# Expert stage's head reordered, key-projection inputs fetched there, values' maximum taken from absolute values, last key tile in a buffer of its own

**Trace summary.** One profiled execution on the slowest core, in us unless ns is written; L12 is line 12 of the kernel. 1 busy time (PEld: TensorE's weight loads), 2 busy tenths in 40 slices (PEclk: granted clock), 3 DMA queues, 4 the chain that ended last, 5 costly groups with the idle time before them and its releaser, 6 DMA issues. The chain is left out here.

```text
span 727.8 us, 12676 instructions
## 1 busy us (share of the span) xinstructions
PE 625.3 (86%) x4703; PEld 412.0 (57%) x4703; DVE 487.0 (67%) x768; ACT 381.1 (52%) x739; POOL 329.2 (45%) x261
## 2 busy tenths in 40 slices
PE   3867999987699899999966588889888879889996
PEld 1433455444577677788752355555555566667774
DVE  3358999973543333689988699999999944423221
ACT  2147865523121122366646699999999932222221
POOL 1039999982111120135631888888798920000000
PEclk9989999997699999999995698876888859999999
DMA  8927300004066862144444688988879539700000
GB/s 347 334 72 290 117 0 1 0 0 136 1 191 190 235 195 66 31 123 145 138 137 146 128 159 158 167 139 168 155 152 152 111 60 402 295 2 0 0 0 15
DMA packets 97418, 93.85 MB, mean 129 GB/s; under 512 B 70480, under 2 KB 88080, under 8 KB 93200
## 3 DMA queue, kind: packets, MB, share of 16 engines
q1 hardware_dynamic: 84752, 86.72, 44.0%
q10 hardware_dynamic: 12608, 6.36, 3.0%
HBM read 69.66 MB, written 6.62 MB: 105 GB/s over the span
## 5 line engine op out<-in xcount | busy, mean ns | idle before, releaser
L1865 DVE TENSOR_REDUCE d_nmax<-d_psum 128x1 f32<-128x1024 f32 x128 | 152.2, 1213 | 5.0 <-PE d_psum L2020 4.7
L2020 PE MATMUL d_psum<-kst,qT 96*128 96x512 bf16 x256 | 98.2, 481 | 30.7 <-ACT d_e L1961 14.0
L426 POOL TENSOR_TENSOR b_h<-b_h,b_cb 128x1024 f32<-128x1024 f32 x32 | 87.6, 2738 | 6.8 <-DVE b_h L476 6.3
L1961 ACT ACTIVATE d_e<-d_psum,d_nmax 128x1024 f32<-128x1024 f32 x64 | 71.3, 1118 | 15.6 <-DVE d_nmax L1865 14.8
L1845 POOL TENSOR_SCALAR d_rounded<-w_early,d_lift 128x1024 f16<-128x1024 f32 x62 | 70.2, 1132 | 17.9 <-ACT d_lift L1965 13.7
L1845 POOL TENSOR_SCALAR d_rounded<-d_e,d_lift 128x1024 f16<-128x1024 f32 x64 | 71.9, 1123 | 13.7 <-issue 7.5
L476 DVE TENSOR_TENSOR_SCAN b_h<-b_dA,b_psum 128x1024 f32<-128x1024 f32 x32 | 73.1, 2286 | 2.5 <-ACT b_dA L531 2.0
L1961 ACT ACTIVATE w_early<-d_psum,d_nmax 128x1024 f32<-128x1024 f32 x64 | 71.3, 1119 | 1.4 <-DVE d_nmax L1865 1.4
L531 ACT ACTIVATE b_dA<-b_dtT,b_A 128x248 f32<-128x248 f32 x128 | 53.7, 490 | 33.1 <-DVE b_h L476 28.1
L1631 PE MATMUL k_psum<-k_wkv,k_ctxT 128*128 128x256 f32 x256 | 64.1, 381 | 1.4 <-PEq L809 1.4
L2047 PEld LDWEIGHTS d_psum<-d_ident_f,d_rounded 128*128 128x128 f16 x512 | 46.2, 125 | 33.0 <-issue 23.2
(11 more groups left out here) (397 smaller groups left out, 1179.1 us busy)
## 6 DMA issues: line engine op xcount, KB each, us to landing
kst<-kT_scratch SPq DMA_DIRECT2D x84, 128.0 KB, 2.8
w<-in_w SPq DMA_DIRECT2D x8, 1088.0 KB, 19.6
b_cb<-c_scratch SPq DMA_DIRECT2D x4, 2048.0 KB, 7.2
w_early<-in_w0gu SPq DMA_DIRECT2D x8, 768.0 KB, 5.2
w_late<-in_w0gu SPq DMA_DIRECT2D x8, 768.0 KB, 5.4
kT_scratch<-k_kT ACTq DMA_DIRECT2D x16, 384.0 KB, 2.7
a_ctxT<-in_ctxT SPq DMA_DIRECT2D x2, 2048.0 KB, 11.7
a_ctx<-in_ctx SPq DMA_DIRECT2D x2, 2048.0 KB, 20.2
```

Source lines behind the costliest of these rows:

```text
L426: nc.gpsimd.tensor_tensor(hv, hv, cv, ALU.mult).then_inc(hc_ready, 1)
L1865: nc.vector.tensor_reduce(nm[:, t, m:m + 1, f:f + 1], quarter(m, j).unsqueeze(1), AX.X, ALU.max, negate=True).then_inc(nm_ready, 1)
L1961: nc.scalar.activation(e[j].unsqueeze(1), quarter(m, j).unsqueeze(1), ACT.Exp, bias=nm[:, t, m:m + 1, f], accum_out=zp[:, t, m:m + 1, f]). ...
L2020: last = nc.tensor.matmul(quarter(m, j)[:, b * 512:(b + 1) * 512], qT[0:QROWS, m:m + 1, t * P:(t + 1) * P], kst[m % 2][0:QROWS, at:at + 51 ...
```

**Starting point.**

| what | before |
|---|---|
| median of 3 runs | 723.83 us (721.99 to 726.32) |
| profiled execution | 729.57 us, span 727.8 us |
| busy share of the span | PE 86%, DVE 67%, ACT 52%, POOL 45% |
| 178 to 186 us (top-k): busy | DVE 6.18 of 8.00 us, PE 2.23, granted clock 0.79 |
| 186 to 196 us (first gathers): busy | PE 7.75 of 10.00 us, granted clock 0.50 |
| 196 to 293 us (expert loop): busy | PE 94.34 of 97.00 us, granted clock 0.98 |
| 321 to 345 us (key steps): busy | DVE 23.02 of 24.00 us, ACT 16.75, PE 24.00 |
| 345 to 358 us (key steps): busy | DVE 12.55 of 13.00 us, ACT 7.88, PE 12.96 |
| 387 to 406 us (first head): busy | DVE 11.79 of 19.00 us, ACT 11.22, PE 10.40, POOL 7.17 |
| keys' first reduction (line 1468), steps 4, 5 and 15, start | 318.13, 324.83 and 374.11 us |

**Task.**

```python
# layer 0, experts: 64 experts, 6 of them per token, 256 tokens
scores = sigmoid(x @ gate_w)
topk_ids = grouped_topk(scores + bias)          # 4 of 8 groups, then 6 of 64
topk_w = scores[topk_ids] / sum * 2.5
y = routed_moe(x, topk_w, topk_ids)             # silu(gate) * up, down, per expert
out = y + (silu(x @ ws_gate) * (x @ ws_up)) @ ws_down
# layer 1, cross-attention: 16 heads of 16, 4096 keys
q = fq_sym(x @ Wq + bq, per token and head)     # fq_sym: scale by max|.|/127, round, scale back
k, v = cond @ Wkv + bkv
k = fq_sym(k, per key and head)
v = fq_sym(v, axis=keys)                        # needs max|v| over all 4096 keys, per column
attn = fq_unsigned(softmax(q @ k.T))
out = (attn @ v) @ Wp + bp
```

**Patch.** In the expert stage, TensorE's warming matmuls go from 14 to 5; ScalarE loads the sigmoid table early and takes the scores ahead of the copy of the normed tokens; VectorE starts on the routing without the shared expert's product, which comes behind the first one-hot matrix; the weights of the chosen experts come behind the second; the shared expert's transposes and down projection go into the first turns of the loop. The inputs of the key projection are fetched at the head and no longer in the loop. In the key stage ScalarE writes each tile of values a second time as absolute values, and VectorE takes running maxima of them; query parts are spread by ScalarE, and their rests are formed by GpSimd. The reduction across partitions goes to the end of this stage, and its scale to the start of the next. The last key tile has a third buffer, from which the first two heads' rows are loaded straight, not through DRAM. One turned tile's copy goes from VectorE to ScalarE.

```diff
 # expert stage, sync
                 for s in range(2, 4):
                     load_experts0(sp, g, d, s, s)
+                load_kv_inputs(sp, d, g)
...
-                    if grp == KV_LOADS_AT:
-                        load_kv_inputs(sp, d, g)
 # vector
-                dve.wait_ge(shared_silu_ready, 1)
-                nc.vector.tensor_tensor(shared_a[:, :, :], shared_silu[:, :, :],
...
-                route0(nc, step, r, sel_ready, w_ready)
+                route0(nc, step, r, sel_ready)
...
                 choose(0)
+                dve.wait_ge(shared_silu_ready, 1)
+                nc.vector.tensor_tensor(shared_a[:, :, :], shared_silu[:, :, :],
...
                 choose(1)
+                weigh0(nc, step, r, w_ready)
 # scalar
                 ln.scalar(act)
+                act.preload_act_table(ACT.Sigmoid)
...
+                act.wait_ge(logits_done, 1)
+                nc.scalar.activation(r.scores[:, :, :], logits_psum, ACT.Sigmoid).then_inc(scores_ready, 1)
                 act.wait_ge(xn_ready, 1)
                 nc.scalar.activation(xp[0][:, :, :], xn[:, :, :], ACT.Copy).then_inc(part_ready, 1)
-                act.wait_ge(logits_done, 1)
-                nc.scalar.activation(r.scores[:, :, :], logits_psum, ACT.Sigmoid).then_inc(scores_ready, 1)
 # tensor
-                keep_warm(nc, g, ps[:, 7, :], 14)
+                keep_warm(nc, g, ps[:, 7, :], 5)
...
                     if it < NGRP:
                         gather(it)
+                    if it == 0:
+                        turn_shared()
                     if 1 <= it <= NGRP:
                         gate_up(it - 1)
+                    if it == 1:
+                        down_shared()
 # key stage, vector
                 def values_so_far(m):
-                    if m in V_CHUNKS:
-                        dve.wait_ge(v_read, V_CHUNKS[m][1])
-                        values_max(nc, step, v, vam[:, :] if m == 4 else vstep[:, :], V_CHUNKS[m])
-                        if m > 4:
-                            step(nc.vector.tensor_tensor(vam[:, :], vam[:, :], vstep[:, :], ALU.max))
+                    dve.wait_ge(va_ready, m + 1)
+                    if m > 3:
+                        dve.wait_ge(vrun_ready, m // 2 - 1)
+                    before = va[0] if m == 3 else vrun
+                    nc.vector.tensor_tensor(vrun[:, :, :], before[:, :, :], va[m // 2 % 2][:, :, :], ALU.max).then_inc(vrun_ready, 1)
...
                 for m in range(STEPS):
                     quantize_keys(m)
-                    values_so_far(m)
                     queries(m)
+                    if m >= 4 and m % 2 == 0:
+                        values_so_far(m - 1)
...
-                copy_turned(LAST - 2)
+                values_so_far(LAST)
+                dve.wait_ge(vrun_ready, STEPS // 2 - 1)
+                step(nc.vector.tensor_tensor(vrun[:, 0:KPS, :], vrun[:, 0:KPS, :], vrun[:, KPS:, :], ALU.max))
+                copy_turned(LAST - 1)
...
-                copy_turned(LAST - 1)
+                nc.vector.tensor_tensor(vam[:, :], vrun[:, 0, :], vrun[:, 1, :], ALU.max).then_inc(vam_ready, 1)
                 copy_turned(LAST)
 # gpsimd
+                pool.wait_ge(vam_ready, 1)
+                nc.gpsimd.partition_all_reduce(g["vall"][:, :], vam[:, :], P, RMAX).then_inc(g["vall_ready"], 1)
+                pool.wait_ge(g["vall_ready"], 1)
 # scalar
                 def copy_values(m):
                     act.wait_ge(v_psum, m + 1)
-                    nc.scalar.activation(v[:, m * KPS:(m + 1) * KPS, :], psum_kv(m, 1), ACT.Copy).then_inc(v_read, 1)
+                    nc.scalar.activation(v[:, m * KPS:(m + 1) * KPS, :], psum_kv(m, 1), ACT.Copy).then_inc(v_copied, 1)
+                    if m >= 4 and m % 2 == 0:
+                        act.wait_ge(vrun_ready, m // 2 - 2 if m > 4 else 1)
+                    nc.scalar.activation(va[m // 2 % 2][:, m % 2 * KPS:(m % 2 + 1) * KPS, :], psum_kv(m, 1),
+                                         ACT.Abs).then_inc(va_ready, 1)
...
+                    if m in (7, 9, 11):
+                        query_part((m - 7) // 2)
 # attention stage, sync (scalar likewise)
-                for s in range(2):
-                    sp.wait_ge(g["kT_stored"][s], STEPS // 2 * 16)
+                last_keys(sp, g["kT_last"], kst[0], k_in[0], 0, range(TAKEN, len(PRODUCTS)))
+                sp.wait_ge(g["kT_stored"][0], STEPS // 2 * 16)
+                sp.wait_ge(g["kT_stored"][1], (STEPS // 2 - 1) * 16)
 # gpsimd
-                pool.wait_ge(vam_ready, 1)
-                nc.gpsimd.partition_all_reduce(vall[:, :], g["vam"][:, :], P, RMAX).then_inc(vall_ready, 1)
 # vector
-                values_max(nc, step, g["v"], vlast[:, :], (V_CHUNKS[14][1], STEPS))
-                nc.vector.tensor_tensor(g["vam"][:, :], g["vam"][:, :], vlast[:, :], ALU.max).then_inc(vam_ready, 1)
...
-                        if m == 0 and j == 5:
-                            value_scale()
...
+                value_scale()
                 rounds(vector_head)
```

More of the change, by code:

```diff
@@ L676 @@
 WDN0 = GRP * D
-KV_LOADS_AT = 9
 BIAS_AT = 11
@@ L685, in load_experts0, with route0 @@
     sp.dma_start(g["w0"][s][0:F0, WGU0:SLOT0], d["w0dn"][grp]).then_inc(g["w0_in"][s], 16)
-def route0(nc, step, r, sem_sel, sem_w):
+def route0(nc, step, r, sem_sel):
     step(nc.vector.tensor_tensor(r.ext[:, :, 0:E0], r.scores[:, :, :],
@@ L711, in route0, with weigh0 @@
     step(nc.vector.tensor_scalar(r.pos[:, :, :], r.sel[:, :, :], -FAR, FAR, ALU.mult, ALU.add))
+def weigh0(nc, step, r, sem_w):
     step(nc.vector.tensor_tensor(r.w[:, :, :], r.sel[:, :, :], r.scores[:, :, :], ALU.mult))
@@ L900, in _ @@
                 choose(0)
+                dve.wait_ge(shared_silu_ready, 1)
+                nc.vector.tensor_tensor(shared_a[:, :, :], shared_silu[:, :, :],
+                                        ps[:, GU, 0:TC * GU0].rearrange("p (t f) -> p t f", t=TC)[:, :, F0:], ALU.mult)\
+                  .then_inc(shared_a_ready, 1)
                 choose(1)
+                weigh0(nc, step, r, w_ready)
                 for it in range(NGRP + 4):
@@ L967, in _ @@
                         keep_gathered(it)
+                    if it == 0:
+                        act.wait_ge(shared_aT_done, 1)
+                        nc.scalar.activation(shared_aT[:, :, :], at_psum, ACT.Copy).then_inc(shared_aT_ready, 1)
                     if 1 <= it <= NGRP:
@@ L1000, in _ @@
                 last.then_inc(shared_done, 1)
[L1001 to L1007, removed]
                 pe.wait_ge(sel_ready, 1)
@@ L1015, in _, with turn_shared, down_shared @@
                 pe.wait_ge(pos_ready, 1)
+                def turn_shared():
+                    pe.wait_ge(shared_a_ready, 1)
+                    for t in range(TC):
+                        last = nc.tensor.transpose(at_psum[:, t, :], shared_a[:, t, :], ident[:, :])
+                    last.then_inc(shared_aT_done, 1)
+                def down_shared():
+                    pe.wait_ge(shared_aT_ready, 1)
+                    for t in range(TC):
+                        nc.tensor.matmul(acc[t], shared_aT[:, t, :], down_s, start=False, stop=False, skip_group_check=True)
                 def gather(grp):
@@ L1306, in layer1_memory @@
     g["v"] = sb("v", [P, NKC, D])
-    g["vam"] = sb("v_absmax", [P, D])
     g["qs"] = sb("qs", [P, TC, H, 100], BF16)
-    g["kT_stored"] = [sem(f"kT_stored{s}") for s in range(2)]
+    g["kT_stored"] = [sem(f"kT_stored{s}") for s in range(3)]
     g["w_inT"] = sb("w_inT", [P, KC, 2 * INNER])
@@ L1336, in kv_inputs @@
     g["bias_ready"] = sem("k_bias_ready")
+    g["vall"] = sb("v_absmax", [P, D])
+    g["vall_ready"] = sem("v_absmax_ready")
+    g["kT_last"] = sb("k_kT_last", [P, K_PARTS * KC, KPS * P], BF16)
     g["k_early"] = [sem(f"k_early{s}") for s in range(2)]
@@ L1359, in load_keys, with last_keys @@
              .then_inc(done, 16)
+def last_keys(queue, src, dst, done, head, rows=range(len(PRODUCTS))):
+    for j in rows:
+        queue.dma_start(dst[j:QROWS:len(PRODUCTS), LAST_KEYS], src[head * HD:(head + 1) * HD, PRODUCTS[j][1] * KC, :])\
+             .then_inc(done, 16)
 def turn_queries(nc, g, flatb, heads):
@@ L1372 @@
 EARLY = slice(0, EARLY_STEPS * KPS * P)
[L1373 to L1380, removed]
+LATE = slice(EARLY_STEPS * KPS * P, NK - KPS * P)
+LAST_KEYS = slice(NK - KPS * P, NK)
 def kv_stage(nc, d, g):
@@ L1389, in kv_stage @@
         wkv, wq, bq, cT, bias_rows = g["wkv"], g["wq"], g["bq"], g["ctxT"], g["bias_rows"]
-        v, vam, qs = g["v"], g["vam"], g["qs"]
-        vstep = sb("k_v_step_max", [P, D])
+        v, qs = g["v"], g["qs"]
+        va = [sb(f"k_v_abs{s}", [P, 2 * KPS, D]) for s in range(2)]
+        vrun = sb("k_v_running_max", [P, 2 * KPS, D])
+        vam = sb("k_v_own_max", [P, D])
         ki = sb("k_ki", [P, KPS, D], I16)
@@ L1395, in kv_stage @@
         parts = [sb(f"k_parts{s}", [P, K_PARTS, KPS, D], BF16) for s in range(2)]
```

(95 more changed lines are left out.)

8 lines of the change are left out of this document (removed).

**Predicted.** Bounds: a serial chain in the expert head, VectorE with TensorE close behind in the key steps, the cross-partition reduction delaying the first head's rounding. Sum: 723.8 - 4.5 - 5 - 3.5 = about 711 us, range 705 to 718.

**Outcome.** Faster: a run takes 1.1% less time than it did.

The changed kernel takes 715.38 us (median of 4 runs, 715.06 to 716.55) against 724.13 us (median of 4, 721.99 to 726.32): ratio 0.9887, 95% interval 0.985 to 0.9924. Single runs of the kernel before lay between 715.0 and 730.4 us. The profiled execution took 715.68 us, its span is 713.6 us. The two profiled executions lie 13.9 us apart, more than the medians, because the profiled one of before was 5.4 us above its median; the scan stage, which the change does not touch, alone took 135.2 us in it and 133.3 us after. So the traces are read stage by stage. A stage runs from its first norm to the next stage's first instruction on VectorE; "to the positions" is the start of the sum with the counts, from the stage's start.

A forecast was written before the change was run, and what follows sets the result against it.

The forecast's parts named there:

- The sum of 13 us of gain: Whole kernel: expert head -4.5 us, key steps -5 us, tail and first head -3.5 us, from 723.8 to about 711 us.
- Expert stage, forecast -4.5 us: Expert stage's head: a serial chain sets it; reordering it nets -4.5 us after about 1 us given back.
- fewer warming matmuls: Expert head: 14 warming matmuls hold up the transposes; with five, about 2.5 us go.
- scores ahead of the shared expert: Expert head: routing waits behind the shared product and a second table load; earlier scores save some 1.5 to 2 us.
- the weights' delay: Expert head: taking the chosen experts' weights out from before the positions saves about 1.2 us.
- 1 us given back in the loop: Expert loop: the shared expert's matmuls fall into the PE-bound loop and give back about 1 us.
- fetching the projection's inputs at the head is free: Expert head: fetching the key projection's inputs earlier costs nothing, as the DMA engines are nearly idle there.
- Key steps, forecast -5 us: Key stage's steps: VectorE is full; of -13 us of its work only about -5 us reach the end.
- TensorE's pace would take over: Key steps: TensorE stands close behind VectorE, at an estimated 4.6 to 4.7 us a step against 5.1 before.
- VectorE's load: Key steps: value reductions and query work leave VectorE, six running maxima of about 1.2 us come in: -13 us.
- the forecast's strongest rival: Key steps: ScalarE slowest at about 5.8 us a step; with the reduction holding the stage's end, near 728 us; slower: 0.03.
- Tail and first head, forecast -3.5 us: Key stage's end, attention's start: rounding's 4.8 us wait and a 2.3 us reduction go, end waits about 3 us; net -3.5.

**Why the prediction held in its range, and where its steps failed.**

Forecast were 711 us (705 to 718), faster; measured were 715.38 us against 724.13, 8.75 us less (ratio 0.9887, 0.985 to 0.9924). Direction and range held. The sum of 13 us of gain was too large: of the 5 us from the key steps 1.2 came, and most of what the attention stage's start gained was lost again a head later. That the time still lies in the range owes as much to the range's width as to the sum. Against the first trace of the kernel before, the three changed stages are 10.7 us shorter, against a second trace of it 4.5.

**The main cause of the gain is the expert stage's head.** With the expert stage's part of the change alone the kernel took 715.4 us against 721.96; with the key and attention part alone it took 721.71 against 723.08. As ratios, which are estimated over the runs and are no quotients of these medians, that is 0.9928 (0.9891 to 0.9965) and 0.9996 (0.9961 to 1.003). The stage took 128.2 and 122.2 us in two traces of the kernel before, and 118.4 in the changed kernel. The two ratios multiply to 0.9924, the whole measured 0.9887; the difference lies within the intervals and is not put down to anything.

**Expert stage, forecast -4.5 us: right in mechanism, its parts off in size.** The forecast was 2.5 us from fewer warming matmuls, 1.5 to 2 from scores ahead of the shared expert, 1.2 from the weights' delay, and 1 us given back in the loop. From the first trace of the kernel before to that of the changed kernel, the transposes came 2.65 us earlier, the routing another 2.40, the positions only 0.33 more, since a mask operation of 0.17 us took 1.08 beside a GpSimd operation. Against the second trace the routing and the positions gain the same, but the transposes only 0.6 us: there the 14 warming matmuls took 3.18 us at a granted clock of 1.00, in the first trace 5.23 us at 0.58. So the head's gain was 5.4 us against the first trace and 3.4 against the second; what the fewer warming matmuls bring depends on the clock that an execution has there. With 14 put back into the changed kernel, the stage was 1.7 us longer. The rest of the head's reordering is read from the traces, not tried part by part. The 1 us was spent in the loop (the shared expert's down projection, 187.75 to 188.72 us). From the positions to the stage's end it is still 105.6 us in the changed kernel and 106.0 in the second trace of before, which lost 1.4 us there to a wait for weights that the changed kernel does not have. In the first trace of before it is 110.0 us, with a wait of 2.7 us and a lower clock behind it and at the loop's start.

That fetching the projection's inputs at the head is free was right: no wait of TensorE for weights is left in the changed kernel's loop. The reason given for it, DMA engines nearly idle there, holds only for part of the head: in the kernel before their busy share was 0.58 from 164 to 178 us, and 0.03 from 178 to 186. That the old place cost something was not forecast. With the fetch put back in the loop there was a wait of 0.9 us, and the loop took about 1 us longer than in traces with the same clock at its start (105.1 us from the positions on, against 104.0 and 104.1).

**Key steps, forecast -5 us: failed.** From step 4 to step 15 (counted from 0) they take 54.8 us instead of 56.0, and the stage, with its longer tail, 88.3 us as before. The step that failed is that TensorE's pace would take over once VectorE had less to do. It did so only in steps 6 to 10, at 4.62 us each (318.22 to 336.69), just as forecast. VectorE's load fell by less than half of what was forecast: its busy time in the stage is 6.2 us less, not 13. There are seven running maxima and two merges of them instead of six maxima, and several operations stretch beside GpSimd. Two things that the forecast left out took the rest. The absolute values have two buffers, and at the fifth tile ScalarE waits 1.99 us for VectorE's first maximum; TensorE stalls behind it, and steps 4 to 6 take 11.34 us where twice 4.62 were due. With a third buffer alone they took 9.27 us, and the stage fell to 86.3. In steps 10 to 14, at 5.02 us each, the query rests that went to GpSimd hold VectorE up: scaling the keys took 1.96 us instead of 0.69, a running maximum 2.17 instead of 1.22, and the two steps that hold a rest took 6.03 and 5.98 us. This second part, about 1.6 us (4 times 0.4), is read from the overlap in the trace, not tried by a run. ScalarE, which the forecast's strongest rival made the slowest engine, did not become that: in steps 6 to 10 it was busy for 14.96 of 18.5 us, in steps 10 to 14 for 17.81 of 20.1, less than VectorE (18.91).

**Tail and first head, forecast -3.5 us: right there, and given back a head later.** From the last keys' reduction to the stage's end it became 11.90 us instead of 10.64, 1.3 us longer where 3 were forecast. From there until the first head's values are rounded it is 16.0 us instead of 21.1. That makes -3.8. The forecast stopped at that point. The first head's transposes, now earlier, are issued right behind loads of 256 KB, 128 KB and 1 MB of weights that are needed later, on the same queue. Issuing the pair of transposes takes 9.59 us instead of 4.67, the third head's keys come late, and TensorE waits 3.79 us. The second head's turn to the third is 15.87 us long (401.11 to 416.98, by the rounding of values), the one before it 11.54. So the attention stage is only 0.6 to 0.9 us shorter than before. With those weights loaded near the end of the stage, and all else as changed, it took 208.3 us instead of 213.9: the gain was real, and the queue ate it.

**What to carry to other kernels.**

When a wait at a stage's start is removed, ask what is issued next on the same DMA queue: a load that lay in idle time can come to lie ahead of what is now urgent. Work that moves from a full engine to another needs a buffer for the time between producer and consumer, or the wait only changes its place. And a stage of the kernel before that takes 122 us in one trace and 128 in another is no base for a difference of 4 us: trace the unchanged kernel a second time before pricing one of its waits.

**What the runs showed of the hardware.**

A wait of TensorE cost more than its length when the clock fell behind it, and whether it fell differed between executions. After the 2.66 us wait for weights in the first trace of before:

```profile
244.60:247.50 2.90, 2.90 (x22) 2.45 (x20) 1.23 (x3) 0.00 (x0) 0.03 (x1) 1.00 0.99 222
250.20:255.00 4.80, 4.76 (x30) 3.04 (x30) 1.05 (x2) 1.23 (x3) 0.93 (x2) 0.64 0.14 33
```

The columns are the window and its length, busy time of PE, PEld (TensorE's weight loads), DVE, ACT and POOL, then the granted clock, the DMA engines' busy share and GB/s. The clock fell from 1.00 to 0.64 in the mean of its two levels, 2.4 and 1.2 GHz, and the turn took 10.48 us instead of 6.17. The stall of TensorE ahead of key step 6 was 1.90 us long both in the changed kernel and in the run with 14 warming matmuls; in the second the clock fell behind it:

```profile
319.00:321.00 2.00, 0.49 (x9) 0.50 (x10) 1.96 (x3) 1.64 (x4) 1.87 (x2) 1.00 0.69 166
321.00:325.00 4.00, 4.00 (x18) 3.07 (x16) 0.00 (x0) 2.58 (x3) 2.48 (x3) 0.57 0.53 161
```

There step 6 began 8.45 us after step 5, in the changed kernel 6.77. That key stage took 92.0 us instead of 88.3, so this explains 1.7 us of the difference; the rest came in later steps.

A VectorE operation that started just behind a GpSimd one was held until about its end: the key scaling, with both inputs in SBUF, began at 338.74, 0.01 us behind a GpSimd subtraction that ran to 340.15, and ended at 340.70. The operation before it, which reads one of its inputs from PSUM, was not held: it began at 338.01, while GpSimd was busy from 337.61 to 338.77, and took its usual 0.69 us. The Trainium skill (SBUF — State Buffer, section "SBUF: two separate sides") says that a GpSimd operation and a VectorE operation with two SBUF inputs take a shared pair of ports as an exclusive lock for a whole instruction. The trace agrees: 1.96 us instead of 0.69 for the scaling.

A pair of DMA transposes issued right behind loads of 1.4 MB in all, the last of them 1 MB, held up the issuing of what followed on the queue by about 5 us (9.59 us against 4.60 with the loads moved). The Trainium skill (DMA: Bandwidth & Descriptors, section "Queues, rings and completion order") says that descriptors of one queue are consumed in ring order on each DMA engine; the delay that went when the loads were moved fits that. What was late in the trace is the issuing of the transposes, and why it takes longer behind the loads is not shown.

The reduction across partitions on GpSimd is recorded with 1.15 us. In the kernel before, GpSimd then filled a small tile, and its next heavy operation, the rounding, came 7.53 us after that, 4.8 us after its factor was there. With the reduction at the end of the stage ahead, the rounding starts 0.1 us behind its factor (383.46 against 383.35). That the reduction made the gap is read from its place in the trace; it was not moved alone.
